# Up-projection of the third layer's expert blocks: one pass of the rows' high part over both weight parts, halves summed on VectorE

### What does this kernel compute?

```python
def _L2_ffn_ref(x, Wsh_up, Wsh_down, Wrt_up, Wrt_down, W_router):
    ...
    probs = jax.nn.softmax(xt @ W_router, axis=-1)
    top_v, top_i = jax.lax.top_k(probs, K_TOP)
    gate = jnp.sum(jax.nn.one_hot(top_i, E_rt, dtype=xt.dtype) * top_v[..., None], axis=1)
    rt_mid = jax.nn.gelu(jnp.einsum('th,ehd->ted', xt, Wrt_up), approximate=False)
    routed_out = jnp.einsum('ted,edh->th', rt_mid * gate[:, :, None], Wrt_down)
    ...
x = x + 0.5 * _L2_ffn_ref(_layernorm(x, axis=-1), ...)
```

### What does the change do?

`MWH` and `MWL` become the two halves of one tile `MW`, at the addresses they had. In the ungated layer a block's up-projection has two matmuls instead of three for each of its two chunks of 128 input features: `GH` by high and low weights together, 256 columns into two 128-column halves of a bank, and `GL` by the high weights into the first half. VectorE adds the halves into `HB` (`halves_sum`), and ScalarE activates `HB` in place. Gated layers keep `mm3`.

```diff
-        MWH = r.put('MWH', [P, MOEW], F32R)
-        MWL = r.put('MWL', [P, MOEW], F32R)
+        MW = r.put('MW', [P, 2, MOEW], F32R)
+        MWH, MWL = MW[:, 0, :], MW[:, 1, :]
...
# TensorE, up(b)
-                    last = mm3(bank[UP_BANK[b % 2]][:, 0:F2], (GH[:, b % DEEP, x], GL[:, b % DEEP, x]), (MWH[:, part], MWL[:, part]),
-                               k == 0, k == KC - 1)
+                    if m.gated:
+                        last = mm3(...)
+                    else:
+                        both = bank[UP_BANK[b % 2]][:, 0:2 * F2].rearrange('p (h f) -> p h f', h=2)
+                        nc.tensor.matmul(both, GH[:, b % DEEP, x], MW[:, :, part], start=k == 0, stop=False)
+                        last = nc.tensor.matmul(both[:, 0, :], GL[:, b % DEEP, x], MWH[:, part], start=False, stop=k == KC - 1)
...
# ScalarE, hidden(b)
+                if not m.gated:
+                    act.wait_ge(b_act, n + 1)
+                    nc.scalar.activation(HB[:, b % DEEP, 0:m.F], HB[:, b % DEEP, 0:m.F], m.act).then_inc(b_hid, 1)
+                    return
                 act.wait_ge(b_up, n + 1)
                 if b >= DEEP:
                     act.wait_ge(b_hturned, n - DEEP + 1)
-                act_of = nc.scalar.activation(HB[:, b % DEEP, 0:m.F], bank[UP_BANK[b % 2]][:, 0:m.F], m.act)
-                act_of.then_inc(b_act if m.gated else b_hid, 1)
+                nc.scalar.activation(HB[:, b % DEEP, 0:m.F], bank[UP_BANK[b % 2]][:, 0:m.F], m.act).then_inc(b_act, 1)
...
-            if not m.gated:
-                nc.scalar.sem_inc(b_act, m.blocks)
...
# VectorE
+            def halves_sum(b):
+                n = st.blocks + b
+                dve.wait_ge(b_up, n + 1)
+                if b >= DEEP:
+                    dve.wait_ge(b_hturned, n - DEEP + 1)
+                both = bank[UP_BANK[b % 2]][:, 0:2 * m.F].rearrange('p (h f) -> p f h', h=2)
+                nc.vector.tensor_reduce(HB[:, b % DEEP, 0:m.F], both, AX.X, ALU.add).then_inc(b_act, 1)
...
             for b in range(m.blocks + 3 * LAGS):
                 if b < m.blocks:
                     low(b)
                 if m.gated and LAGS <= b < m.blocks + LAGS:
                     product(b - LAGS)
+                if not m.gated and LAGS <= b < m.blocks + LAGS:
+                    halves_sum(b - LAGS)
                 if 2 * LAGS <= b < m.blocks + 2 * LAGS:
                     hidden_low(b - 2 * LAGS)
```

More of the change, by code:

```diff
@@ L1292, in up @@
                     x = slice(k * P, (k + 1) * P)
-                    last = mm3(bank[UP_BANK[b % 2]][:, 0:F2], (GH[:, b % DEEP, x], GL[:, b % DEEP, x]), (MWH[:, part], MWL[:, part]),
-                               k == 0, k == KC - 1)
+                    if m.gated:
+                        last = mm3(bank[UP_BANK[b % 2]][:, 0:F2], (GH[:, b % DEEP, x], GL[:, b % DEEP, x]), (MWH[:, part], MWL[:, part]),
+                                   k == 0, k == KC - 1)
+                    else:
+                        both = bank[UP_BANK[b % 2]][:, 0:2 * F2].rearrange('p (h f) -> p h f', h=2)
+                        nc.tensor.matmul(both, GH[:, b % DEEP, x], MW[:, :, part], start=k == 0, stop=False)
+                        last = nc.tensor.matmul(both[:, 0, :], GL[:, b % DEEP, x], MWH[:, part], start=False, stop=k == KC - 1)
                 last.then_inc(b_up, 1)
```

### What did one profiled run look like?

How to read it: one execution, slowest core, us unless ns; L and a number is a source line. 1 busy time by engine, 2 the same in 40 slices (tenths; PEclk the granted TensorE clock), 3 DMA queues, 4 the chain that set the end, 5 groups by cost and what they waited for, 6 DMA issues and landing times. The chain is left out here.

```text
span 3243.3 us, 60075 instructions
## 1 busy us (share of the span) xinstructions
PE 2865.9 (88%) x20922; PEld 2564.7 (79%) x20922; DVE 2219.9 (68%) x5794; ACT 1496.1 (46%) x3235; POOL 1554.9 (48%) x1511
## 2 busy tenths in 40 slices
PE   8979999999999899895798987769998868977798
PEld 7869999999999788794587876657776757966697
DVE  6767777777777668765735666568885765664655
ACT  3355666656666523344524334445554334433442
POOL 2345565555565305634600446558883456450144
PEclk9989999999999899997799987869997878989899
DMA  4022122221212300363004343810002452560533
GB/s 152 1 70 72 56 64 62 54 72 56 72 56 68 102 26 18 105 222 104 20 1 175 97 119 117 248 32 2 2 2 85 148 155 81 183 212 1 208 102 104
DMA packets 147764, 285.78 MB, mean 88 GB/s; under 512 B 20674, under 2 KB 70210, under 8 KB 144386
## 3 DMA queue, kind: packets, MB, share of 16 engines
q1 hardware_dynamic: 113458, 211.38, 19.6%
q0 software_dynamic: 21216, 57.96, 6.8%
q10 hardware_dynamic: 12816, 12.78, 1.2%
HBM read 191.59 MB, written 90.45 MB: 87 GB/s over the span
## 5 line engine op out<-in xcount | busy, mean ns | idle before, releaser
L1724 POOL DMA_INDIRECT MXG<-dxn,IDX x250 | 236.4, 946 | 216.4 <-PE bank L1281 170.7
L1736 POOL DMA_INDIRECT YG<-dyo,POSI x192 | 187.7, 977 | 175.5 <-DMA dyo<-YS 105.8
L2688 POOL TENSOR_SCALAR SX<-SX,MN 128x256 f32<-128x256 f32 x256 | 233.3, 928 | 48.1 <-DVE MN L2619 48.0
L1573 POOL TENSOR_TENSOR SHL<-SGS,SHH 128x512 fp32r<-128x512 f32 x36 | 49.7, 1380 | 422.7 <-ACT SHH L1375 420.5
L2619 DVE CUSTOM_DVE_ANT_0 SX<-bank,FMASK 128x128 f32<-128x128 f32 (+1 forms) x512 | 156.0, 351 | 48.7 <-PE bank L2532 48.6
L1098 POOL TENSOR_TENSOR HL<-HID,HH 128x512 fp32r<-128x512 f32 x56 | 72.3, 1291 | 240.4 <-ACT HH L1063 240.3
L1411 ACT ACTIVATE GH<-bank 128x256 fp32r<-128x256 f32 x250 | 95.8, 384 | 177.0 <-PE bank L1281 176.2
L546 PE MATMUL bank<-MWH,GH 128*128 x500 | 172.8, 346 | 0.0
L546 PE MATMUL bank<-MWH,SHH 128*128 128x256 f32 x352 | 112.1, 318 | 60.8 <-POOL SHL L1573 28.2
L548 PE MATMUL bank<-MWH,GL 128*128 x500 | 157.1, 314 | 0.0
L547 PE MATMUL bank<-MWL,GH 128*128 x500 | 157.0, 314 | 0.0
(11 more groups left out here) (465 smaller groups left out, 11638.5 us busy)
## 6 DMA issues: line engine op xcount, KB each, us to landing
dyo<-YS SPq DMA_DIRECT2D x250, 128.0 KB
RAW<-in_wheads SPq DMA_DIRECT2D x68, 320.0 KB, 6.1
BB<-dgates SPq DMA_DIRECT2D x68, 256.0 KB, 3.6
GB<-dgates SPq DMA_DIRECT2D x68, 256.0 KB, 4.4
RAW<-in_eL SPq DMA_DIRECT2D x32, 304.0 KB, 2.9
dkeptL<-MWL SPq DMA_DIRECT2D x32, 304.0 KB, 2.6
dkeptL<-MWH SPq DMA_DIRECT2D x32, 304.0 KB, 5.2
MWH<-dkeptL SPq DMA_DIRECT2D x8, 1216.0 KB, 13.4
```

Of the source, the lines that this page charges most:

```text
L1724: nc.gpsimd.indirect_dma_start(MXG[:, n % XGS, :], None, dxn, bass.IndirectOffsetOnAxis(ap=IDX[:, b:b + 1], axis=0)).then_inc(x_in[n % XGS ...
L1736: nc.gpsimd.indirect_dma_start(YG[:, i % YGS, :], None, dyo[0:m.blocks * P, :], bass.IndirectOffsetOnAxis(ap=POSI[:, c * NT + t:c * NT + t ...
L2688: nc.gpsimd.tensor_scalar(part, part, MN[:, n % RING2, 1:2], None, ALU.subtract).then_inc(s_less1, 1)
```

### How long did it take before?

| what | value |
|---|---|
| time, median of three | 3246.6 us |
| the profiled execution, its own time | 3245.24 us |
| its span in the trace | 3243.3 us |
| mean granted TensorE clock | 0.923 |
| busy over the span: TensorE, VectorE, ScalarE, GpSimd | 2865.9, 2219.9, 1496.1, 1554.9 us |
| first `L2` block stage, first to last row transpose | 2004.0 to 2079.0 us |
| its part 2010 to 2080: TensorE, VectorE, ScalarE busy; clock | 65.03, 41.77, 35.28 of 70.00 us; 0.89 |
| second `L2` block stage, first to last row transpose | 2548.8 to 2619.9 us |
| its part 2554 to 2620: TensorE, VectorE, ScalarE busy; clock | 63.08, 44.02, 35.59 of 66.00 us; 0.92 |
| waits of VectorE for the `YS` store, same two parts | 14.1 us, 3.1 us |
| waits of TensorE for the gathered `MXG`, same two parts | 3.0 us, 2.7 us |

### What was predicted before the run?

The prediction took a ScalarE-VectorE loop of 1.82 us a step, against TensorE's 1.33, to bound both stages. 15 and 11 us more, plus 6 for waits and drain, made 32 us slower: 3279 us, range 3262 to 3300.

### Did it help?

Slower: a run takes 0.74% more time than it did.

| what | before | after |
|---|---|---|
| time, median of 10 runs | 3246.72 us (3236.03 to 3250.23) | 3269.66 us (3263.13 to 3274.93) |
| ratio after to before, 95% interval | | 1.0074 [1.0062, 1.0086] |
| the profiled execution, its time and span | 3245.24, 3243.3 us | 3269.18, 3267.3 us |
| mean granted TensorE clock | 0.923 | 0.928 |
| first stage: first to last row transpose, then last start of a `YS` copy | 2004.0, 2079.0, 2085.8 us | 2003.3, 2085.7, 2096.4 us |

The kernel is slower by 22.9 us at the medians. From the first transpose to the last copy the first stage takes 93.1 us instead of 81.8 and the second 92.4 instead of 78.1: 11.3 and 14.3 us more, 25.6 together, where the span grew by 24.0. So the change costs its time in the two stages where it acts.

The account below looks back on a forecast made before the run.

Parts of the forecast that it names:

- Its mechanism: In both stages, ScalarE and VectorE wait for each other in a closed one-step loop: 1.82 us a step against 1.33.
- six start-to-start distances: ScalarE and VectorE within one step: 0.34, 0.46, 0.17, 0.31, 0.20 and 0.34 us, together 1.82 us.
- sum to GELU (estimate): From VectorE's sum to ScalarE's GELU: 0.46 us, a 256-element operation of 0.42 plus 0.04 of signalling.
- The saving on TensorE: Up-projection: two of six matmuls a block removed, saving 0.22 us a block, 21 us over 94 blocks.
- 47 steps of 1.82 us: Each stage's 47 blocks take about 86 us instead of 71 and 75: 15 and 11 us more.
- The 6 us kept for old waits and a longer drain: Both stages: 6 us added for what is left of gather and store waits and for a longer drain.
- The rival: Loop start overlaps more, VectorE and ScalarE stay below TensorE's 1.11 us: 3226 us; chance of over 0.2% faster 0.05.
- the 21 us of TensorE: TensorE's saving of 0.22 us a block over 94 blocks, coming through whole only on the faster side, 3226 us.

### Why was the prediction right?

The prediction was 3279 us (3262 to 3300), slower; 3269.66 us was measured. Its mechanism held; its sum was 9 us too high, with one term too large and one too small.

**The main cause.** A block's way in these stages is: TensorE transposes the gathered rows, ScalarE and VectorE split them (GH, then GL), TensorE multiplies with the up weights, VectorE adds the two halves (the sum), ScalarE applies GELU; TensorE transposes again, ScalarE and VectorE split again (HTH, then HTL), TensorE multiplies with the down weights and VectorE copies the result (YS). In one step each engine does each of its operations once, every one for a different block, in a fixed order. The new addition on VectorE closes a loop with ScalarE inside each step: ScalarE's GELU waits for the sum, ScalarE's HTH copy stands behind GELU, VectorE's HTL subtraction waits for HTH, and VectorE's next GL stands behind HTL and the YS copy. A step takes 1.83 us instead of 1.33, and the two stages got 25.6 us longer. Moving the HTH copy ahead of GELU, with every operation kept, brought the step to 1.40 us and the kernel to 3238.35 us, a ratio of 0.9995 [0.9982, 1.0007] to the kernel before. That ScalarE and VectorE take their instructions strictly in order is also what the Trainium skill states ("TensorE: Matmul & The Clock Gate", Part 1, Architectural detail); the trace agrees, with ScalarE idle for 1.08 us ahead of GELU, and the HTH copy, which doesn't need the sum, 0.21 us behind it.

**The loop's terms.** The prediction added six start-to-start distances, five of them from the trace before; in the trace after they are, in order:

| distance | predicted | measured |
|---|---|---|
| GL to sum | 0.34 | 0.33 |
| sum to GELU (estimate) | 0.46 | 0.46 |
| GELU to HTH | 0.17 | 0.21 |
| HTH to HTL | 0.31 | 0.29 |
| HTL to YS | 0.20 | 0.21 |
| YS to the next GL | 0.34 | 0.33 |
| step | 1.82 | 1.83 |

**The saving on TensorE.** The prediction put it at 0.22 us a block, if a 256-column pass cost no more than a narrow one, and took it to be off the path. Both held. With the wide pass but without the sum, so that the product with the low weights is missing from the result, the undisturbed step was 1.11 us instead of 1.33; with three narrow passes and the sum the time was 3267.87 us, ratio 1.0074 [1.0052, 1.0097], as if the passes had never been merged.

**What was mis-sized.** The prediction took 47 steps of 1.82 us, 86 us, from the first to the last row transpose of a stage, and so 26 us more than before over both stages. Measured were 82.4 and 80.4 us, 7.4 and 9.3 more than before, 16.7 together. Three things made the term too large. 47 blocks have 46 steps between them, which is 1.8 us less a stage. The first six steps of a stage, in which VectorE doesn't hold all four operations yet, took 7.6 and 9.0 us instead of 11.0. And the transposes run ahead: the first one of a stage starts 0.9 us before its GL, the last one 2.9, which moves 2 us of each stage behind the last transpose. Five long steps of 2.16 to 3.56 us in the first stage took 3.6 us of this back.

The 6 us kept for old waits and a longer drain were too few. From the last transpose to the start of the last YS copy the time grew from 6.8 to 10.7 us and from 7.0 to 12.0, 8.9 us together. About 3 of these are the transposes that end further ahead of the last GL (2.9 us, before 1.5 and 0.9). The other 5 to 6 fall behind the last GL, and among them the last YS copy of the second stage waited 1.84 us for a store, 0.36 before. 16.7 and 8.9 make the 25.6 us, where the prediction had 26 and 6: the two errors partly cancel, so the total came nearer than its larger term.

**What it read wrongly.** The prediction put all that a stage took before beyond 47 undisturbed steps, 12.5 and 8.6 us, down to waits for gathers and stores. A part of it was TensorE's clock. From 2554 to 2566 us the kernel before was granted 0.57, mostly the lower level (0.50 of full speed, 1.2 GHz), with TensorE busy all 12.00 us, and its first eight GL steps of the second stage took 14.8 us where eight undisturbed ones take 10.6. The changed kernel also starts the stage at a low clock (0.72 from 2555 to 2560 us, 0.66 to 2566, then 1.00), but its first eight steps took 12.7 us. So the changed kernel was faster there, before the loop cost it 0.50 us a step.

**The rival.** The prediction's other side was that the 21 us of TensorE come through whole, 3226 us. The order in which ScalarE works forbade it, as argued. But the prediction made that order the only obstacle, and it wasn't. With the order changed, so that GELU no longer holds back HTH, the step is 1.40 us and not 1.11: a second loop is left, GL, sum, GELU, GH, GL, of 0.34 + 0.45 + 0.22 + 0.39 us. And even without the sum the saving didn't come whole: that kernel took 3237.13 us, ratio 0.9985 [0.9973, 0.9998], about 5 us by the ratio, while TensorE waited longer for gathered rows (14.6 and 8.5 us over the two stages, 6.2 and 5.8 before).

### What carries over to other kernels?

When an operation moves to another engine in a software pipeline, write down each engine's fixed order within one step and follow the waits until they come back to the start; five distances read from the trace of the old kernel and one estimate for the new operation gave the new step time, 1.82 us here against 1.83 measured. Count the steps between the blocks, 46 for 47, and treat the first ones, which aren't full yet, and the drain apart. An engine that is less busy than the bottleneck can still set the pace through such a loop, and swapping two independent operations can open it (1.83 to 1.40 us). Before counting on a saving on the busiest engine, look for what waits just behind it: of 0.22 us a block, 21 us over both stages, about 5 were left while the waits for gathers and stores grew. And look at the granted clock before calling slow steps waits.

### What did the runs show of the hardware?

Four up matmuls, two of 256 columns and two of 128, take 0.50 us with their weight loads, six of 128 columns 0.71: about 0.12 us for each in both cases, at a granted clock of 1.00. The starts are uneven (0.21 and 0.17 us behind a wide one, 0.06 behind a narrow one), but the loads start 0.11 to 0.13 us apart, though the trace gives each 0.19 us. So the spacing doesn't follow the columns of the matmuls here and fits the load ahead of each. The Trainium skill ("TensorE: Matmul & The Clock Gate", LDWEIGHTS) states that a load takes about its columns divided by 1.2 in nanoseconds; for 128 columns that makes an estimate of 107 ns. The 0.11 us agree with it; no run here changed the load by itself.

Operations of one engine follow each other closer than they last when the next is ready: 0.33 us between starts for VectorE operations of 0.41 to 0.42 us. That is why its four operations, 0.43 + 0.41 + 0.28 + 0.42 = 1.54 us by their durations, fit into a step of 1.40.
